# A graph attention kernel: normalised x stored transposed and loaded for the projections, square root moved, edges in step order

## The chip, the core and the metric

The kernel runs on one core of a Trainium2 chip. TensorE (PE) multiplies matrices, VectorE (DVE), ScalarE (ACT) and GpSimd (POOL) work on tiles in the on-chip memory, and SyncE (SP) issues DMAs; ACT and POOL can issue DMAs too. Each engine runs its own instructions in order and waits on semaphores. The metric is the device time in microseconds (us). Times come from one profiled execution, of 6481.61 us; the median of three runs is 6482.27 us.

## What is computed

x has 6250 rows of 256, and src and dst are 200000 edges, sorted by dst. The layer adds three branches of the layer-normalised x:

```python
def gat_layer(x, W, a_l, a_r, b, src, dst, num_nodes):
    z = (x @ W).reshape(num_nodes, heads, d)
    e = el[src] + er[dst]                      # el, er: z times a_l, a_r, summed per head
    e = jnp.where(e > 0, e, NEG_SLOPE * e)
    ex = jnp.exp(e - segment_max(e, dst)[dst])
    alpha = ex / segment_sum(ex, dst)[dst]
    return segment_sum(z[src] * alpha[:, :, None], dst) + b
```

It runs twice, with two heads of 128 and then one of 256. Beside it there is an attention of 8 heads of 32 without softmax between rows (queries, keys and values by Wqkv, keys and queries normalised by the root of their sum of squares, sums of products of keys with values over all rows), and after both a mixture of 8 experts.

## The kernel before

Nodes lie in 50 tiles of 128 rows, edges in 13 x 128 tiles of 128 (a table of 128 x 1664 numbers). The stages follow one another with a barrier between. Engines synchronise by semaphores whose names the text gives.

**First stage** (`first_stage`, L161). SP loads x and the edges, and stores the edges' numbers as floats (L290), a copy of dst shifted by one entry (`window`, L291 to L293, loaded back at L303), three tables of src for the softmax (L305, L307), zeros for `er` (L308, L311), and x as `xtab` (6.4 MB, L314). DVE works out at which step each tile of edges is summed (`tile_of`), the statistics of x, and the first edge of each node (L425 to L435: POOL gathers a row of dst for each of 50 tiles at L264 in groups of 10 with two buffers, DVE compares them). ACT and PE run the loop of z over the tiles: normalise (L522), transpose (L473), copy xT (L527), project (L481), copy z to `zs` (L534), which SP stores to `ztab` (L320). After that, POOL has gathered the edges in step order (L271), DVE subtracts the first node (L449), PE transposes (L500) and DVE copies (L452, L453), one tile of 13 at a time, and PE and ACT transpose the weights of the projections (L507, L559).

**Softmax** (`edge_softmax`, L562, once per layer, a and b). First block: 98 units of 2048 edges. SP loads the low bits of src (L631), ACT the high ones (L610), DVE builds one-hot masks (L702), PE multiplies them with the node terms (L649, L652), DVE reduces (L707). Rows 0 and 32 of the tile `far` are set to one by DVE (L670). Second block: PE transposes the values (L741), DVE copies them (L761), scans them for the maximum per node (L771), and ACT takes exp (L805) and stores it (L807). Third block: POOL gathers the stored weights by tile (L825), PE transposes (L835), DVE copies them to T["ex"] (L842).

**First gather** (`gather_and_sum`, L899). 1616 steps in 50 rounds of 32 and a tail. In each step POOL gathers 128 rows of z (L879; the copy of 32 indices, L870, comes once a round ahead of step 24, and waits with the gathers until ACT has freed a half of the ring of 16 rows), ACT scales them by the weights (L967), PE multiplies with a one-hot matrix into one of two PSUM buffers (L1013), and DVE adds that to the node tile (L1106). DVE also makes one-hots for eight steps at a time (L863). Between the steps each round takes one tile of x through the attention, at steps written out by hand as `n ==` in each engine's program: ACT normalises x (L977, step 4), PE transposes (L1053, 9), ACT copies xT (L982, 12), PE projects (L1058 at 14, L1063 at 17), DVE adds the bias (L1135 at 15, L1138 at 18), squares and sums (19, 20), ACT takes the root (L985, 23), DVE the reciprocal (26) and the query (27), keys at 30 and 31; in the next round PE sums keys with values every fourth step (L1023) and the side sums at step 6 (L1031, added by DVE at 7).

The second projection, the second softmax, the second gather with its mix (w_ names) and the experts follow. The same gather code runs in the second gather.

Helpers: `gated` waits on a semaphore from a register, `ch.link` waits until the instruction before it has finished.

## Time and profile before

| | before |
|---|---|
| median of three runs | 6482.27 us (6482.05 to 6482.45) |
| profiled execution | 6481.61 us, its span 6479.6 us |
| busy share of the span | PE 80%, DVE 57%, POOL 51%, ACT 41% |
| first stage | 0 to 197 us |
| softmax a | 199 to 638 us |
| first gather | 639 to 2851 us |
| second projection, softmax b | 2852 to 3245 us |
| second gather | 3246 to 5285 us |
| experts, to the end | to 6480 us |

An engine that is busy much is not by that the bound of a stage: what counts is which wait ends last in it. The stages are separated by barriers, so each can be read by itself, and what leaves the path of one stage leaves the span.

### The profile page before, as it was taken

Reading aid. Unit: us, or ns where it says so; the run is one execution under the profiler, and the core shown is the slowest. Engines: PE = TensorE matmul, PEld = TensorE weight load, DVE = VectorE, ACT = ScalarE, POOL = GpSimd, SP = SyncE. Lnnn points to the kernel's source line nnn. Section 1 sums busy time; section 2 is a strip of 40 time slices with the busy share of each in tenths; the row PEclk is TensorE's granted clock in tenths of the full one; section 3 lists DMA queues with packets and bytes.
Section 4 is the critical chain, followed back from the end, with each engine's and each line's share of the span. In section 5 each row is a group of like instructions: output and inputs, shape, how many; then the busy total and the mean of one; then the engine's idle time right before and its main releaser. Section 6 shows DMA issues by size and latency. Waiting matters only on the chain. (4 is left out here: it accounts for less than half of the span.)

```text
span 6479.6 us, 139542 instructions
## 1 busy us (share of the span) xinstructions
PE 5192.4 (80%) x32853; PEld 3578.8 (55%) x32853; DVE 3683.6 (57%) x7448; ACT 2666.7 (41%) x6829; POOL 3327.4 (51%) x3578
## 2 busy tenths in 40 slices
PE   4693778877887787766678888888888859999999
PEld 3692333333333333336556566656666628888888
DVE  5686666666666666657766656556566562222222
ACT  4000444444444444431045555555555523333333
POOL 4401677777777777733077777777777740000000
PEclk8795899999999999988889999999999969999999
DMA  6551333333333333326533333333333340000000
GB/s 214 127 183 58 99 105 101 102 104 104 101 103 104 103 101 104 104 71 183 174 110 114 114 114 114 114 114 114 114 114 115 114 143 5 5 6 6 5 6 6
DMA packets 292582, 631.35 MB, mean 97 GB/s; under 512 B 80902, under 2 KB 159505, under 8 KB 292410
## 3 DMA queue, kind: packets, MB, share of 16 engines
q0 software_dynamic: 162080, 431.46, 23.6%
q1 hardware_dynamic: 116410, 195.02, 9.1%
q10 hardware_dynamic: 14048, 4.37, 0.6%
q8 instruction: 18, 0.29, 0.0%
q14 instruction: 26, 0.21, 0.0%
HBM read 582.31 MB, written 48.27 MB: 97 GB/s over the span
## 5 line engine op out<-in xcount | busy, mean ns | idle before, releaser
L879 POOL DMA_INDIRECT g_row<-ztab,g_idx x1616 | 1540.8, 953 | 512.5 <-issue 484.9
L879 POOL DMA_INDIRECT w_row<-ztab,w_idx x1616 | 1531.6, 948 | 485.9 <-issue 428.2
L1013 PE MATMUL g_ps<-g_scaled,g_onehot 128*128 128x258 f32 x3232 | 1116.8, 449 | 455.3 <-DVE acc L1106 304.6
L1338 PE MATMUL w_ps<-w_scaled,w_onehot 128*128 128x257 f32 x3232 | 1123.0, 440 | 350.4 <-ACT w_scaled L1270 234.3
L1013 PEld LDWEIGHTS g_ps<-g_scaled,g_onehot 128*128 128x128 f32 x3232 | 564.4, 205 | 1188.6 <-ACT g_scaled L967 594.9
L1270 ACT ACTIVATE w_scaled<-w_row,ex 128x256 f32<-128x256 f32 x1616 | 813.2, 508 | 871.5 <-DMA w_row<-ztab,w_idx 863.9
L1414 DVE TENSOR_TENSOR acc<-acc,w_ps 128x257 f32 x1616 | 682.2, 422 | 764.8 <-PE w_ps L1338 689.7
L1106 DVE TENSOR_TENSOR acc<-acc,g_ps 128x258 f32 x1616 | 683.9, 423 | 717.7 <-PE g_ps L1013 516.3
L967 ACT ACTIVATE g_scaled<-g_row,ex 128x128 f32<-128x128 f32 x3232 | 986.4, 389 | 190.7 <-DMA g_row<-ztab,g_idx 108.7
L1338 PEld LDWEIGHTS w_ps<-w_scaled,w_onehot 128*128 128x128 f32 x3232 | 527.6, 202 | 679.6 <-ACT w_scaled L1270 543.6
L1710 DVE SCALAR_TENSOR_TENSOR acc<-f_pY,f_wt,acc 128x256 f32 (+1 forms) x400 | 175.4, 480 | 842.8 <-PE f_pY L1845 842.8
L1773 ACT ACTIVATE f_h<-f_pH,f_add,f_mul 128x256 f32<-128x256 f32 x800 | 407.8, 560 | 561.2 <-PE f_pH L1824 561.2
L1023 PE MATMUL g_pK<-g_KF,g_vpad 128*97 128x512 f32 (+1 forms) x800 | 483.0, 691 | 2.9 <-DVE g_KF L158 2.9
L1325 PEld LDWEIGHTS w_qY<-KVS,w_QT 128*128 128x128 f32 x3136 | 394.8, 191 | 29.4 <-ACT w_QT L1290 18.0
L1325 PE MATMUL w_qY<-KVS,w_QT 128*128 128x33 f32 x3136 | 386.5, 268 | 0.0
L1824 PE MATMUL f_pH<-f_h,f_w 128*128 128x256 f32 x1600 | 381.8, 381 | 0.6
L1824 PE MATMUL f_pH<-f_xT,f_w 128*128 128x256 f32 x1600 | 379.9, 380 | 0.9 <-ACT f_xT L1779 0.9
L1845 PE MATMUL f_pY<-f_wo,f_h 128*128 128x256 f32 x1600 | 380.5, 381 | 0.0
L1824 PEld LDWEIGHTS f_pH<-f_xT,f_w 128*128 128x128 f32 x1600 | 304.9, 191 | 42.9 <-issue 1.3
L1845 PEld LDWEIGHTS f_pY<-f_wo,f_h 128*128 128x128 f32 x1600 | 300.0, 190 | 47.1 <-issue 8.3
L1824 PEld LDWEIGHTS f_pH<-f_h,f_w 128*128 128x128 f32 x1600 | 300.1, 190 | 45.7 <-issue 6.9
L1311 PE MATMUL w_qT<-ident,w_QF 128*128 128x128 f32 x1764 | 283.8, 286 | 12.2 <-DVE w_QF L158 11.6
(418 smaller groups left out, 6380.2 us busy)
## 6 DMA issues: line engine op xcount, KB each, us to landing
l_loa<-src_lo_d SPq DMA_DIRECT2D x98, 512.0 KB
l_lob<-src_lo_d SPq DMA_DIRECT2D x98, 512.0 KB
g_row<-ztab,g_idx POOLq DMA_INDIRECT x1616
w_row<-ztab,w_idx POOLq DMA_INDIRECT x1616
xtab<-acc SPq DMA_DIRECT2D x1, 6400.0 KB, 28.1
ztab<-zs SPq DMA_DIRECT2D x50, 128.0 KB, 1.7
g_x<-xtab SPq DMA_DIRECT2D x50, 128.0 KB
ztab<-z_zs SPq DMA_DIRECT2D x50, 128.0 KB
```

The costliest lines, as they stand in the source:

```text
L879: pool.indirect_dma_start(G[n][:, :], None, ztab, bass.IndirectOffsetOnAxis(ap=idx[:, slot, first + n:first + n + 1], axis=0)).then_inc(s_ ...
L967: ins = act.activation(GS[:, m, h * w:h * w + w], G[m][:, h * w:h * w + w], ACT.Copy, scale=T["ex"][:, bass.ds(at + n, 1), h])
L1013: pe.matmul(ps[n % NB][:, :], OH[:, m, :], GS[:, m, :], start=True, stop=True).then_inc(s_mm, 1)
L1023: pe.matmul(pK[h % 4][0:rows, :], values, KF[:, h % KEPT * MAIN:(h % KEPT + 1) * MAIN], start=False, stop=False, skip_group_check=True).th ...
L1106: dve.tensor_tensor(to, to, ps[n % NB][:, :], ALU.add).then_inc(s_add, 1)
L1270: act.activation(GS[:, m, 0:C], G[m][:, :], ACT.Copy, scale=T["ex"][:, bass.ds(at + n, 1), 0]).then_inc(s_gs, 1)
L1325: mm = pe.matmul(flat[:, h * V1:(h + nh) * V1], QT[:, g % 3, c % 4, :], rhs, start=False, stop=c == CH - 1, skip_group_check=True)
L1338: pe.matmul(ps[n % NB][:, :], OH[:, m, :], GS[:, m, :], start=True, stop=True).then_inc(s_mm, 1)
L1414: dve.tensor_tensor(to, to, ps[n % NB][:, :], ALU.add).then_inc(s_add, 1)
L1773: ins = act.activation(h[:, e % 2, c, :], p[e % 2][:, c, :], ACT.Relu, bias=add[:, layer, k:k + 1], scale=mul[:, layer, k:k + 1])
L1824: mm = pe.matmul(p[e % 2][:, m, :], w[:, e, c, m * P:m * P + P], h_of(c), start=c == 0, stop=c == 1)
L1845: mm = pe.matmul(pY[e % 2][:, u, :], h2[:, e % 2, c, u * P:u * P + P], wo[:, e, c, :], start=c == 0, stop=c == 1)
```

## The change

The first stage stores the transposed normalised x that it makes for z as a table `ntab`, one more store per tile, and the first gather loads it where it loaded x; its normalisation, transposes and copy of xT are gone. In the first gather the hand-written steps move (side sums 6 to 5, projections 14 and 17 to 8 and 11, norms 19 and 20 to 13 and 14, root 23 to 25, reciprocal and query to 28). The edge tables are kept in the order of steps from the first stage on: the edges are gathered by POOL ahead of the row tiles, transposed two tiles at a time in the middle of the z loop, and every table for the softmax is made from them. `window` and its load are replaced by two small copies within the chip. The softmax then runs over 101 units, takes its rows of ones from memory, transposes values in groups of four tiles, and turns the weights back on PE and ACT with no third block.

```diff
-UNITS = (ET + UA - 1) // UA
+UNITS = (STEPS + UA - 1) // UA
...
+        ntab = dram("ntab", ((TOK + 1) * P, C), F32)
...
                 pool.wait_ge(s_tiles, 1)
-                pool.wait_ge(s_dw, 5 * 16)
+                pool.wait_ge(s_dw, 2 * 16)
+                for j in range(JT):
+                    off = bass.IndirectOffsetOnAxis(ap=T["tile_of"][:, j:j + 1], axis=0)
+                    for name, rows_of in (("dst", dst_rows), ("src", src_rows)):
+                        pool.indirect_dma_start(rows_of[:, j * P:j * P + P], None, D[name].rearrange("(t e) -> t e", e=P), off).then_inc(s_ge, 16)
                 for k in range(NT):
...
+                        sp.wait_ge(s_xt, i * 2 + (u + 1))
+                        sp.dma_start(ntab[bass.ds(i * (2 * P) + u * P, P), :], xT[:, u, :, :].rearrange("p c n -> p (c n)")).then_inc(s_nt[u], 16)
                         sp.wait_ge(s_zc, i * 2 + (u + 3))
                         sp.dma_start(ztab[bass.ds(i * (2 * P) + u * P, P), :], zs[:, u, :]).then_inc(s_zd[u], 16)
...
+                for k in range(JS):
+                    a, b = 2 * k, min(2 * k + 2, JT)
+                    dve.wait_ge(s_m, k + 1)
+                    for part, to in enumerate((T["src_of"], T["dst_of"])):
+                        dve.tensor_copy(to[:, :].rearrange("p (r j) -> p j r", j=JT)[:, a:b, :], pp[k % 2][:, 0:b - a, part, :]).then_inc(s_r, 1)
...
                 turn(0, 0)
+                pairs(0, K)
+                for k in range(JS):
+                    pe.wait_ge(s_l, 1)
...
+                            mm = pe.transpose(pp[k % 2][:, j % 2, a, :], rows_of[:, j * P:j * P + P], ident[:, :])
+                    mm.then_inc(s_m, 1)
+                pairs(K, PAIRS - 1)
...
+                def neighbours():
+                    act.wait_ge(s_ge, 2 * JT * 16)
+                    act.dma_start(dx[1:P, 0:1], dx[0:P - 1, COLS:COLS + 1]).then_inc(s_b, 16)
+                    act.dma_start(dx[0:P - 1, COLS + 1:COLS + 2], dx[1:P, 1:2]).then_inc(s_b, 16)
...
-                def transposed(j, u):
+                def transposed(j, u, stored=None):
+                    if stored is not None:
+                        gated(act, "act", s_nt[u], stored * 16)
                     act.wait_ge(s_t, j + 3)
...
+                    for row in (0, 32):
+                        sp.dma_start(far[row:row + 1, :, :].rearrange("a r e -> a (r e)"), D["ones"].rearrange("(a e) -> a e", a=1)).then_inc(s_ones, 16)
...
-                    for row in (0, 32):
-                        dve.memset(far[row:row + 1, :, :], 1.0).then_inc(s_rows, 1)
...
+                            for j in range(a, b):
+                                mm = pe.transpose(px[n % 2][:, j - a, :], vP[0][h][:, j * P:j * P + P], ident[:, :])
+                            mm.then_inc(s_xm, 1)
...
-                        act.dma_start(D["ex"][h].rearrange("(p c) -> p c", c=COLS), vP[0][h][:, :]).then_inc(s_exd, 16)
-                        act.wait_ge(s_exd, h * 17 + 17)
...
+                            act.wait_ge(s_xm, n + 1)
+                            act.copy(T["ex"][:, :, h].rearrange("p (r j) -> p j r", j=JT)[:, a:b, :], px[n % 2][:, 0:b - a, :]).then_inc(s_xr, 1)
...
-                        if n == 23:
+                        if n == 25:
                             act.wait_ge(s_n2, i + 1)
...
-                    if n == 6:
+                    if n == 5:
                         gated(pe, "pe", s_kf, i * 9 + 2)
...
-                        if n == 9:
-                            pe.wait_ge(s_xs, i + 1)
+                        if n == 8:
+                            gated(pe, "pe", s_xl, i * 16 + 16)
                             gated(pe, "pe", s_sum, i + 2)
...
-                        if n == 14:
-                            gated(pe, "pe", s_xt, i + 1)
                             for c in range(2):
                                 mm = pe.matmul(pQ[:, :], xT[:, c, :], wqkv[:, c, 0:2 * C], start=c == 0, stop=c == 1)
...
-                        if n == 17:
+                        if n == 11:
...
-                    if n == 26:
+                    if n == 28:
                         dve.wait_ge(s_rt, i + 2)
...
-                    if n == 27:
+                    if n == 28:
                         gated(dve, "dve", s_qs, i * 16 + 16)
```

## Rows read from the trace of the kernel before

**Rows 1.** Tiles g_row, w_row: ns min/median/max, first and last start.
```profile
L879 POOL DMA_INDIRECT g_row<-ztab,g_idx x1616: 940/946/1194, 640.3 to 2835.7; - x180
...
L879 POOL DMA_INDIRECT w_row<-ztab,w_idx x1616: 942/946/1175, 3247.3 to 5273.9; - x180
```

**Rows 2.** Waits, whole span: who waited for whom, us in total, times, longest.
```profile
POOL g_idx L870 <- ACT g_scaled L967: 133.6, 49, 7.7
...
ACT g_rt L985 <- DVE g_nrm L1145: 421.0, 49, 8.6
```

**Rows 3.** Groups by line, 1022.37 to 1064.82: busy us, mean ns, idle before them.
```profile
L1013 PE MATMUL g_ps<-g_scaled,g_onehot 128*128 128x258 f32 x64 | 21.0, 429 | 9.5 <-DVE acc L1106 7.1 <-ACT g_scaled L967 2.2 <-issue 0.2
...
L1106 DVE TENSOR_TENSOR acc<-acc,g_ps 128x258 f32 x33 | 14.0, 423 | 13.4 <-PE g_ps L1013 9.3 <-DVE acc L1106 1.9 <-DVE g_nrm L1149 0.8
```

**Rows 4.** Timeline of DVE in that round: start, us, operation, idle before it.
```profile
1029.83 0.42 DVE L1106 TENSOR_TENSOR acc<-acc,g_ps 128x258 f32 x1 [1.63 <-PE g_ps L1013]
...
1062.68 0.42 DVE L1106 TENSOR_TENSOR acc<-acc,g_ps 128x258 f32 x1 [2.15 <-PE g_ps L1013]
```

**Rows 5.** First stage: ACT and SP timelines, landing of the z stores, one window.
```profile
83.08 0.37 ACT L534 COPY zs<-p_Z 128x256 f32<-128x256 f32 x1 [34.66 <-DMA ztab<-zs]
...
110.25 0.38 ACT L534 COPY zs<-p_Z 128x256 f32<-128x256 f32 x1
...
110.61 0.37 ACT L527 COPY xT<-p_T 128x256 f32<-128x256 f32 x1
...
110.80 0.33 SPq L320 DMA_DIRECT2D ztab<-zs  x1
...
111.78 0.37 ACT L534 COPY zs<-p_Z 128x256 f32<-128x256 f32 x1
...
DMA to landing us min/median/max: 1.7/1.7/3.2
...
0.00:83.00 83.00, 9.91 (x78) 7.41 (x78) 50.62 (x112) 6.66 (x16) 29.78 (x47) 0.82 0.93 312
```

**Rows 6.** Timeline of ACT: first and last of eight copies of transposed weights.
```profile
188.73 0.37 ACT L559 COPY wqkv<-p_w 128x256 f32<-128x256 f32 x1 [33.94 <-PE p_w L507]
...
196.78 0.37 ACT L559 COPY wproj<-p_w 128x256 f32<-128x256 f32 x1 [0.78 <-PE p_w L507]
```

**Rows 7.** Timeline of DVE: the compare loop's first operation and the one behind it.
```profile
93.51 1.49 DVE L428 TENSOR_TENSOR ends<-ex,node 128x1280 f32<-128x1280 f32 x1
...
149.05 0.41 DVE L431 TENSOR_SCALAR e_equal<-e_equal 128x50 f32<-128x50 f32 x1
```

**Rows 8.** Groups by line, DVE, 199 to 222: the one-row memsets.
```profile
L670 DVE MEMSET l_fara<- 1x8192 bf16 x2 | 13.8, 6885 | 3.5 <-issue 3.5
```

**Rows 9.** Timelines of SP: loads of one unit each, merged, in either layer.
```profile
258.56 169.95 SPq L631 DMA_DIRECT2D l_loa<-src_lo_d  x59
...
2982.54 180.08 SPq L631 DMA_DIRECT2D l_lob<-src_lo_d  x96
```

**Rows 10.** Timelines of DVE and PE: copies of transposed values, first layer.
```profile
525.72 0.29 DVE L761 COPY l_P00a<-m_pt0a 128x128 f32<-128x128 f32 x1
...
536.65 3.62 DVE L771 TENSOR_TENSOR_SCAN m_Fa<-starts,l_P00a 128x1664 f32<-128x1664 f32 x1
...
526.06 0.48 PE L741 MATMUL m_pt0a<-ident,l_vala 128*128 128x128 f32 x1 [7.12 <-DVE l_P00a L761]
526.34 0.42 PE L741 MATMUL m_pt1a<-ident,l_vala 128*128 128x128 f32 x1
```

**Rows 11.** Timelines of ACT and DVE: last Exp, last copy of ex, both layers.
```profile
597.13 1.59 ACT L805 ACTIVATE l_P01a<-l_P01a 128x1664 f32<-128x1664 f32 x1 [28.71 <-DVEq L799]
...
637.75 0.43 DVE L842 COPY ex<-x_pa 128x256 f32<-128x256 f32 x1 [2.07 <-PE x_pa L835]
...
3216.06 1.59 ACT L805 ACTIVATE l_P00b<-l_P00b 128x1664 f32<-128x1664 f32 x1 [38.19 <-DVEq L799]
...
3244.89 0.29 DVE L842 COPY ex<-x_pb 128x128 f32<-128x128 f32 x1 [1.47 <-PE x_pb L835]
```

More of the change, by code:

```diff
@@ L218, in first_stage @@
         s_zd = [sem(f"p_z_stored{u}") for u in range(2)]
+        s_nt = [sem(f"p_xT_stored{u}") for u in range(2)]
         rows = E // COLS
@@ L749, in _ @@
                             pe.transpose(pc[:, 0:1], rows_[:, 3, d:d + P], ident[0:1, 0:1]).then_inc(s_mr, 1)
+                            if d == 0 and h:
+                                weights(h - 1)
+                    weights(H - 1)
                 @block.vector
@@ L846 @@
+                        act.activation(vP[0][h][:, :], vP[0][h][:, :], ACT.Exp).then_inc(s_exp, 1)
+                        for n in range(h * per, h * per + per):
+                            _, a, b = groups[n]
+                            act.wait_ge(s_xm, n + 1)
+                            act.copy(T["ex"][:, :, h].rearrange("p (r j) -> p j r", j=JT)[:, a:b, :], px[n % 2][:, 0:b - a, :]).then_inc(s_xr, 1)
+                    act.wait_ge(s_xr, len(groups))
 RING = 16
```

335 lines of the change are left out of this document (152 added, 183 removed).

## The prediction

> **What bounds the kernel now.** I first compared the two gather stages, which hold two thirds of the span, by the first and last of their row gathers on POOL. Both issue 1616 gathers with a median of 946 ns. The second stage needs 3247.3 to 5273.9, 2026.6 us, or 1.254 us a gather: that is POOL's own pace, and 32 gathers (one round of the loop) take 40.1 us. The first stage needs 640.3 to 2835.7, 2195.4 us, 168.8 us more for the same gathers [rows 1]. So in the first stage something other than POOL sets the pace. The view of waits says where it shows: once in each round POOL stands before its copy of indices until ACT has scaled rows, 133.6 us in 49 waits, and ACT stands 421.0 us, up to 8.6 us a time, before its square root, until the norms of DVE are there [rows 2]. That looks as if the square root were the bound. One round taken alone (42.45 us from one xT copy of ACT to the next) says otherwise. PE's sums of rows are 21.0 us busy and idle 9.5 us ahead of them, of which 7.1 us for DVE's additions and only 2.2 us for ACT; DVE's 32 additions were late 9.3 us for PE, 1.9 and 0.8 us for DVE itself and never for a row [rows 3]. PE and DVE hand each other two PSUM buffers in turn, and whoever has extra work makes the other wait: DVE stood 1.63 us for the addition behind the first projection (step 14) and 2.15 us for the one behind the side sums (step 6) [rows 4]. Rows lie ready; the PE and DVE pair is the bound of this stage.
>
> In the first stage the chain is another: ACT stood 34.66 us until 83.08 for a store of z that was queued behind the 6.4 MB of xtab, then ran one tile per 1.5 us to 154.79 (188.73 less its idle 33.94), then all waited for DVE to bring the edges into step order, and eight transposes of weights followed to 197.15 [rows 5, 6]. The softmax stages are one engine after the other, so what leaves them leaves the time.
>
> **Softmax: rows of ones.** DVE's two one-row memsets are 6885 ns each with 3.5 us of idle before them in the first layer; 17.3 us in all, and the second layer shows the same two rows [rows 8]. They become two DMAs of SP that run beside DVE's 6 us of preparation. Two DMAs of 16 KB must land in that cover; the stores of 128 KB here land in 1.7 us [rows 5]. Without the cover they would cost that 1.7 us. Gain 17.3 x 2 = 34.6.
>
> **Softmax: three more units.** The units now run over steps (1612) and not edges (1563): 101 for 98. Each unit has one load of SP: 59 start and end within 169.95 us in the first layer, 96 within 180.08 in the second, each issue 0.33 [rows 5, 9], so a unit takes 169.62 / 58 = 2.92 and 179.75 / 95 = 1.89 us. 3 x 2.92 = 8.8 and 3 x 1.89 = 5.7 us, together +14.5. The path is DVE and the loads of indices in turn, so nothing hides it.
>
> **Softmax: transposes in fours.** In the first layer 26 copies of 128x128 stand between 525.72 and the scan at 536.65, 10.9 us. PE starts transposes 0.28 us apart (526.06, 526.34) [rows 10]. Eight groups in which PE's 0.28 x 4 is the slower half, with two made ahead, come to about 7 us: gain 4, in the second layer with half of them 2. Bounds 0 and 8.
>
> **Softmax: the third block goes.** It stores the weights, gathers them by tile and transposes them. From the end of the last Exp (597.13 + 1.59 = 598.72) to the last copy (637.75 + 0.43 = 638.18) it takes 39.5 us; in the second layer 3216.06 + 1.59 = 3217.65 to 3244.89 + 0.29 = 3245.18, 27.5 us [rows 11]. In its place PE transposes 13 tiles at 0.28 = 3.6 us and ACT copies in groups: a 128x256 copy takes 0.37 us [rows 5], so a group of 512 some 0.6 us, hidden by the next transposes but for the last. About 4.5 us remain. The weights of the first head go beside the second head's scans; of them only the transposes are in PE's queue ahead of the second head's backward carry, 13 x 0.28 = 3.6 us against a scan of 3.6 us and more. Gain 35 + 23 = 58. Bounds: 53, if each strided copy took twice as long, and 60. No row shows ACT writing every 26th word. The rows of PE reading every 26th word of the values show 0.28 us from one to the next [rows 10], no more than a tile takes. The Trainium skill, page SBUF - State Buffer, section Door 1: The DMA port swizzle, says that accesses which each cross into a new 16-byte line pay a penalty. By that rule the tail of each layer would be ACT's and some 2 us longer, 4 us in the sum.
>
> **First stage: the stores of xT.** Each turn now stores 128 KB of xT besides the 128 KB of z, on the same SP queue. ACT may not overwrite xT[u] before the store of two tiles earlier landed. Chain: zs ends at 110.25 + 0.38 = 110.63, SP starts the z store at 110.80, 0.33 us [rows 5]; the xT store follows about 0.15 later at 111.28 and lands 1.7 us on, 112.98, or 2.35 us after zs. Then come xT copy, normalisation and zs: 110.61 to 112.15 is 1.5 us [rows 5]. That is 3.9 us per two tiles, 1.95 a tile, where now 1.5 are taken: 48 tiles x 0.45 = +22. Bounds 0 (the landing is hidden) and +50 (landings double in the fuller queue). The Trainium skill, page DMA: Bandwidth & Descriptors, section Anatomy of one DMA - SWDGE (gpsimd) path, puts a fixed 2.0 us and bytes / 436e3 on a DMA, 2.3 us for 128 KB. By that figure it would be 4.5 us per two tiles, and +36; the landing of 1.7 in the rows is what the sum takes.
>
> **First stage: edges in step order.** POOL's 26 gathers of edges go ahead of its 50 gathers of row tiles, the window store and its load back go, the three index stores move from SP to ACT. Less is queued ahead of xtab: the window, its load and the index stores are 2.9 MB by their shapes, 9 us at the 312 GB/s of the first 83 us [rows 5]. SP now waits for a store and load of the block numbers before xtab, in which the queue runs dry for some 3 us, so I count 6: ACT goes on at about 77.5 for 83.08. PE's transposes of edges move into the middle of the z loop: seven groups at 4 x 0.28 us with latency, +9.5 us, and the five DMAs that ACT issues about +2. Then z ends at 77.5 + 48 x 1.95 + 11.5 = 183, the weights' eight transposes take (196.78 + 0.37 - 188.73) = 8.4 us and a wait of 1 us [rows 6]: 192. DVE has its own chain: the compare loop of row tiles took 93.51 to 149.05, 55.5 us, set by POOL's 30 late gathers [rows 7]; in the new order it starts behind the edges' copies, at about 128, and ends with 5 us of `ends` behind it at about 188. The later of both is 192, against 197.15: gain 5, taken as 4. Bounds: gain 19 (DVE's chain alone, stores hidden), loss 23.
>
> **First gather: what moves.** Removed: the normalisation and the xT copy on ACT and two transposes on PE, 0.3 us a round, DVE's work stays as it was. The first projection moves from step 14 to 8, the second from 17 to 11, the side sums one step forward, DVE's norm work from 19/20 to 13/14, square root from 23 to 25, its users to 28. For ACT alone the gain is its two waits, but they hide no bound: ACT's rows were not what DVE waited for. For the pair I count: the projection at 8 stands beside DVE's one-hot of 1.22 us, which fell elsewhere, so 1.2 of the 1.63 us gap goes; the transposes 0.3; the second projection now lies directly behind the key sums of step 11, and the gap before addition 12 grows by 0.7; bundling reciprocal and query at 28 costs 0.45, since a key sum at 27 no longer hides under them. Net -0.35 us a round, 50 rounds: gain 17. Bounds: -2.3 a round (42.45 down to POOL's 40.1), gain 115; and +2.9, should nothing that moved find cover. The likeliest value is near the present round because the work of the pair is the same [rows 3].
>
> **Sum.** 34.6 - 14.5 + 6 + 58 + 4 + 17 = 105. The profiled execution took 6481.61 us (span 6479.6), the median of the runs is 6482.27, so the two are the same. Forecast 6482 - 105 = 6377.
>
> **Rivals.** (a) POOL becomes the bound: ACT leads by eleven steps, the clumps of PE and DVE even out over sixteen slots, and the round falls to POOL's pace. For it: POOL's pace is only 2.3 us below the round, and DVE idles 12 us in a round of 42.45 [rows 3]. Against: none of that idle time was a wait for ACT. It gives 6482 - 88 - 115 = 6279. (b) The stores of xT hold ACT for longer: a tile takes 2.5 us and more, first stage 23 us slower than now; 6482 - 105 + 27 = 6404. (c) Slower than before: projections, side sums and three key sums all fall in steps 3 to 11, and DVE's norms in 12 to 14. With only two PSUM buffers between, PE works while DVE stands and then the reverse. All that moved is 1.9 + 1.0 us of PE and about as much of DVE; unhidden it makes the round 2.9 us longer, 145 us, and 6482 - 88 + 145 = 6539. It decides from 88 / 50 = 1.8 us a round. (d) The change does not do what it says: strided copies or the DMAs of ones prove slow and the softmax keeps half its gain, 6420.
>
> **How the numbers follow.** Forecast 0.52, (a) 0.20, (b) 0.12, (c) 0.07, (d) 0.05, others 0.04. The range 6265 to 6430 takes in (a), (b) and (d) and the bounds of the first stage, and leaves out (c). A measurement of this kernel can tell about 0.2% from no change. Faster by more: 0.90, within: 0.03, slower: 0.07.
>
> **What would show it.** Right: no third block after the Exp, next stage 4 to 5 us after it; one memset of `far`; softmax units 101 at the same pace; g_row gathers from first to last in about 2178 us with the index copy still late once a round, though ACT's square root waits no more; z tiles 1.95 us apart with ACT held by ntab. Wrong: g_row in under 2110 us, or over 2250; ACT's z loop at 1.5 us a tile; copies of ex above 1 us each.

## The result, and the profile after

The changed kernel takes 6536.51 us in the median of four runs (6532.1 to 6544.6), the kernel before 6482.16 beside it: a ratio of 1.0085, 95% interval 1.0072 to 1.0099. It is slower by 54 us, where 105 us less were forecast. The profiled execution took 6544.6 us (span 6542.9), 63 us more than that of before. All ratios here are of executions in the faster state of the chip; of four with three PSUM buffers, below, two were in the slower one.

First the two gathers, by their tiles (duration min/median/max in ns, first and last start), which answer to [rows 1]:

```profile
L898 POOL DMA_INDIRECT g_row<-ztab,g_idx x1616: 940/946/1009, 598.6 to 2902.9; - x180
...
L898 POOL DMA_INDIRECT w_row<-ztab,w_idx x1616: 942/946/1149, 3297.8 to 5324.7; - x180
```

The first gather starts 41.7 us earlier and needs 2304.3 us for 2195.4: 109 us are lost there. The second needs 2026.9, as before. The view of waits, whole span (total, times, longest), answers to [rows 2]:

```profile
ACT g_scaled L986 <- PE g_ps L1022: 1270.6, 200, 26.8
...
DVE acc L1110 <- PE g_ps L1022: 617.7, 620, 3.3
...
PE g_ps L1022 <- DVE acc L1110: 344.2, 423, 3.9
...
POOL g_row L898 <- ACT g_scaled L986: 295.8, 137, 5.4
...
ACT g_rt L995 <- DVE g_nrm L1149: 46.3, 49, 1.0
```

ACT's wait of 421.0 us before the square root has fallen to 46.3. In its place ACT waits for PE ahead of the rows: ACT wasn't the bound, it only stands elsewhere. POOL now waits for ACT, ACT for PE, and PE and DVE for each other.

By stage, from the same first and last operations in the timelines of both kernels (forecast from the prediction's terms, minus is faster):

| stretch | before | after | difference | forecast |
|---|---|---|---|---|
| first stage, to the first scatter of `er` | 198.95 | 193.75 | -5.2 | -4 |
| softmax a, scatter to first reduction | 33.3 | 26.8 | -6.5 | -17.3 |
| softmax a, units, to the first transpose | 286.0 | 294.7 | +8.7 | +8.8 |
| softmax a, transposes, to the forward scan | 18.4 | 14.1 | -4.3 | -4 |
| softmax a, end of last Exp to first gather | 41.6 | 7.2 | -34.4 | -35 |
| first gather, first start to last end | 2196.3 | 2305.3 | +109.0 | -17 |
| to the end of the second projection | 120.3 | 124.6 | +4.3 | 0 |
| softmax b, to first reduction | 33.9 | 29.6 | -4.3 | -17.3 |
| softmax b, units, to the first transpose | 185.8 | 194.3 | +8.5 | +5.7 |
| softmax b, transposes | 9.3 | 6.6 | -2.7 | -2 |
| softmax b, end of last Exp to second gather | 29.7 | 7.2 | -22.5 | -23 |
| second gather's end to the end | 1204.8 | 1217.3 | +12.5 | 0 |

The stretches left out (both scans with their exponentials, the second gather) differ by 0.3 us at most. Three terms missed: the first gather, the rows of ones, and the experts, which the change doesn't touch. The units of the second layer cost 2.8 us more than forecast, and the 4.3 us in the second projection weren't looked into.

**The gather by steps.** In DVE's timeline each round has 32 additions (L1110). From one start to the next, averaged over 47 rounds (of the loop's 49, without the first and the last), the round went from 43.29 to 45.41 us, 2.12 x 49 = 104 us. By groups of eight steps:

| us | 0-7 | 8-15 | 16-23 | 24-31 | round |
|---|---|---|---|---|---|
| before | 13.06 | 9.86 | 10.32 | 10.05 | 43.29 |
| after | 13.22 | 12.81 | 9.07 | 10.30 | 45.41 |

Steps 8 to 15, into which both projections and the norms moved, are 2.95 us longer; steps 16 to 23, which they left, only 1.25 shorter. DVE's timeline of steps 12 to 15 in one round shows where:

```profile
1046.76 0.42 DVE L1110 TENSOR_TENSOR acc<-acc,g_ps 128x258 f32 x1 [1.67 <-PE g_ps L1022]
1047.10 0.42 DVE L1142 TENSOR_TENSOR g_qkv<-g_pQ,bq 128x256 f32<-128x256 f32 x1
1047.69 0.42 DVE L1110 TENSOR_TENSOR acc<-acc,g_ps 128x258 f32 x1 [0.17 <-issue]
1048.03 0.68 DVE L159 TENSOR_TENSOR g_KF<-g_KF,g_numbers 128x512 f32<-128x512 f32 x1
1048.63 0.69 DVE L1145 TENSOR_TENSOR g_sqk<-g_qkv 128x512 f32<-128x512 f32 x1
1050.08 0.42 DVE L1110 TENSOR_TENSOR acc<-acc,g_ps 128x258 f32 x1 [0.76 <-DVE g_sqk L1145]
1050.42 0.68 DVE L1147 TENSOR_REDUCE g_nrm<-g_sqk 128x16 f32<-128x512 f32 x1
...
1052.09 0.42 DVE L1110 TENSOR_TENSOR acc<-acc,g_ps 128x258 f32 x1 [0.49 <-issue]
```

Step 13 takes 2.39 us (1047.69 to 1050.08; 0.94 before) and step 14 takes 2.01. The features (0.68), the squares (0.69) and a gap of 0.76 lie one behind the other, and the gap's releaser is DVE's own squares.

**The clock.** The windows over the whole gather, before, then after (length, busy us and instructions of PE, PEld, DVE, ACT, POOL; then PEclk, DMA share, GB/s):

```profile
640.00:2836.00 2196.00, 1736.39 (x5320) 820.53 (x5320) 1436.07 (x3273) 1026.03 (x3368) 1550.57 (x1666) 0.92 0.36 102
```

```profile
599.00:2903.00 2304.00, 1799.50 (x5218) 864.82 (x5218) 1445.66 (x3271) 977.53 (x3265) 1538.46 (x1666) 0.87 0.33 97
```

PE has 102 matmuls fewer and is 63 us longer busy. TensorE's granted clock is 2.4 or 1.2 GHz; the mean share fell from 0.92 to 0.87. The profile records each stretch at 1.2 GHz; those between the first addition and the last gather add up to 352 us before and 556 after, and the sums for other kernels below are taken the same way.

**The softmax.** The two memsets of 6885 ns are gone, but DVE then waits for the loads of src_lo (timeline of SP, ACT and DVE at the start of softmax a):

```profile
192.99 0.40 ACTq L643 DMA_DIRECT2D terms<-elr  x1
197.41 0.55 SPq L659 DMA_DIRECT2D l_fara<-ones_d  x2
197.78 26.28 ACTq L641 DMA_DIRECT2D l_fara<-far  x12
198.37 25.38 SPq L665 DMA_DIRECT2D l_loa<-src_lo_d  x7
214.47 0.75 DVE L734 TENSOR_SCALAR l_picka<-l_loa,l_owna 128x2048 bf16<-128x2048 bf16 x1 [10.30 <-DMA l_loa<-src_lo_d]
```

The load issued at 198.37 is there at 214.47. In the kernel before the same store was issued at 198.20, but the memsets held the loads back until 221.02, and DVE then found the first one landed without a wait:

```profile
221.02 14.34 SPq L631 DMA_DIRECT2D l_loa<-src_lo_d  x7
...
226.25 1.42 DVE L702 TENSOR_SCALAR l_picka<-l_loa,l_owna 128x2048 bf16<-128x2048 bf16 x2
```

So the memsets had covered the time of the store.

### The profile page after: what moved, and what is told of

Same layout as the page of the kernel before. It is cut to its first block and busy times, and to the rows that moved or that the text cites. A ratio compares the mean times of both kernels' runs of the same rounds, so it can differ in the third digit from the quotient of the medians.

```text
span 6542.9 us, 139934 instructions
## 1 busy us (share of the span) xinstructions
PE 5259.7 (80%) x33138; PEld 3641.0 (56%) x33138; DVE 3666.9 (56%) x7386; ACT 2627.2 (40%) x6743; POOL 3280.4 (50%) x3539
## 5 line engine op out<-in xcount | busy, mean ns | idle before, releaser
L1022 PE MATMUL g_ps<-g_scaled,g_onehot 128*128 128x258 f32 x3232 | 1147.4, 463 | 501.6 <-DVE acc L1110 344.2
L986 ACT ACTIVATE g_scaled<-g_row,ex 128x128 f32<-128x128 f32 x3232 | 972.9, 388 | 1281.6 <-PE g_ps L1022 1270.6
L1022 PEld LDWEIGHTS g_ps<-g_scaled,g_onehot 128*128 128x128 f32 x3232 | 602.5, 215 | 1206.5 <-issue 619.3
L1110 DVE TENSOR_TENSOR acc<-acc,g_ps 128x258 f32 x1616 | 682.8, 423 | 805.1 <-PE g_ps L1022 617.7
L1032 PE MATMUL g_pK<-g_KF,g_vpad 128*97 128x512 f32 (+1 forms) x800 | 511.4, 728 | 2.8 <-DVE g_KF L159 2.8
```

The lines of the kernel that those rows point to most:

```text
L986: ins = act.activation(GS[:, m, h * w:h * w + w], G[m][:, h * w:h * w + w], ACT.Copy, scale=T["ex"][:, bass.ds(at + n, 1), h])
L1022: pe.matmul(ps[n % NB][:, :], OH[:, m, :], GS[:, m, :], start=True, stop=True).then_inc(s_mm, 1)
L1032: pe.matmul(pK[h % 4][0:rows, :], values, KF[:, h % KEPT * MAIN:(h % KEPT + 1) * MAIN], start=False, stop=False, skip_group_check=True).th ...
L1110: dve.tensor_tensor(to, to, ps[n % NB][:, :], ALU.add).then_inc(s_add, 1)
```

## The experiments

Theory: in the first gather what moved lengthens the round by where it lies. Rivals: what was added costs (loads of xT, a lower clock by itself); the late square root holds ACT; or the side sums do it. All kernels are edits of the changed kernel, and ratios are to the kernel before.

**A ladder from the old slots to the new.** The first kernel puts every slot back (the lines are cut to the step numbers, and the comments, which are not in the code, stand for lines left out):

```diff
-                    if n == 5:   # side sums; their addition 6
+                    if n == 6:   # addition 7
-                        if n == 8:   # first projection; addition 9
+                        if n == 14:  # addition 15
-                        if n == 11:  # second projection; addition 12
+                        if n == 17:  # addition 18
-                    if n == 13:  # squares; sums and maximum 14
+                    if n == 19:  # sums and maximum 20
-                        if n == 25:  # ACT's square root; reciprocal 28, query 28
+                        if n == 23:  # reciprocal 26, query 27
```

> The changed kernel with every slot of the first gather back where it was before (side sums 6/7, projections 14/17 with their additions 15/18, norms 19/20, square root 23, its users 26/27); xT still comes from ntab. Theory (the round is lengthened because projections, their additions and the norms share steps 8 to 15 with two key sums, and PE and DVE have only two PSUM buffers between them): steps 8 to 15 fall from 12.82 us a round to about 9.9, 16 to 23 rise from 9.09 to about 10.3, the round from 45.95 to about 43.4 us, 125 us over 50 rounds, 6536 - 125 = 6410. Rival 1 (what was added costs: the load of xT, the DMA traffic, a lower clock): the round stays at 45.9, 6530 and more. Rival 2 (the new place of the square root holds ACT): also about 6410 here, and root_late tells it apart.

Measured 6442.67 us, 0.9939 (0.9922 to 0.9956). The round is 43.46 us, nearly that of before, and steps 8 to 15 take 9.89. The load of xT, and what it saved on ACT and PE, are worth no more than the 0.17 us a round between the two.

Next, one part at a time goes to its new place. `root_late` moves only the square root and its users (its 10.48 and 10.73 us for steps 24 to 31, and the 45.95 a round above, compare with 10.05, 10.30 and 45.41 in the table of groups):

> As old_slots, but the square root stays at step 25 and its users at 28. Theory: only steps 24 to 31 change by the 0.25 us a round that the comparison of the two traces shows (10.48 against 10.73), 12 us: about 6422. Rival 2 (the late square root holds ACT, and with it the rows that PE needs): as slow as the changed kernel, 6500 and more. A third view (ACT's wait before the square root was a bound of the kernel before, as the change supposes): faster than old_slots by over 20 us.

6480.82 us, 0.9994 (0.9984 to 1.0003): 38 us more, not 12.

`proj_late` also has the side sums at step 5:

> The changed kernel with only the projections, their additions and the norms back at 14/17, 15/18 and 19/20; side sums stay at 5/6, square root at 25, users at 28. Theory: steps 8 to 15 give back 2.9 us a round, 16 to 23 cost 1.2 more, net 1.7 x 50 = 85: about 6450, down to 6435 if the lighter steps let the pair run ahead. Rival (the side sums beside the features at step 5 are the cost): no more than 20 us, 6515.

6462.55 us, 0.9965 (0.9953 to 0.9978): the early side sums gain 18 us here.

`first_early` moves the first projection to 8 besides, `norms_late` the second to 11 too, and the changed kernel has the norms at 13/14 as well:

> The changed kernel with norms at 19/20 and the second projection back at 17, its addition at 18; the first projection stays at 8/9. Theory: the second projection behind the key sums of step 11 costs 0.85 us a round more than at 17, where it hid beside the one-hot: a further 42 us off norms_late, 6446; what is then left over proj_late (6462) is the first projection alone, 8/9 for 14/15, forecast at 0 to +0.9 us a round, so between 6446 and 6500. My prediction had counted a gain of 1.2 us a round for this piece, which would give 6400.

> The changed kernel with only the norms of q and k back at steps 19 and 20; both projections stay early. Theory (each moved piece costs by what it lay beside): in the changed kernel step 13 takes 2.39 us for 0.94 before, which comes back; steps 19 and 20 take 3.32 for 3.81, which is paid again: net 0.96 x 50 = 48 us, and some of the half-clock time goes too: 6536 - 48 = 6488. If the clock alone were the cause, the move of DVE work alone would change little: 6525 and more.

| kernel | moved to its new place | us | step | round | step x 49 |
|---|---|---|---|---|---|
| old_slots | nothing | 6442.67 | | 43.46 | |
| root_late | square root, its users | 6480.82 | +38 | 44.37 | +45 |
| proj_late | side sums | 6462.55 | -18 | 44.15 | -11 |
| first_early | first projection | 6396.99 | -66 | 42.82 | -65 |
| norms_late | second projection | 6444.31 | +47 | 43.57 | +37 |
| changed kernel | norms of q and k | 6536.51 | +92 | 45.41 | +90 |

First_early has a ratio of 0.9876 (0.9862 to 0.9889), norms_late 0.9947 (0.9933 to 0.9961). The kernel before took 6484.88 us beside the first three of the table and 6478.70 beside the next two, so by ratios the first projection gives 58 us, by the rounds 65; no sign changes. First_early lay under the 6446 to 6500 that was expected for it, near the 6400 of the prediction's own term; norms_late lay 44 us under its 6488. Two parts of the change gain and three lose. The norms alone are more than the whole loss. DVE's timeline of norms_late shows the same four steps without them:

```profile
985.90 0.42 DVE L1110 TENSOR_TENSOR acc<-acc,g_ps 128x258 f32 x1 [1.67 <-PE g_ps L1022]
986.24 0.42 DVE L1142 TENSOR_TENSOR g_qkv<-g_pQ,bq 128x256 f32<-128x256 f32 x1
986.84 0.42 DVE L1110 TENSOR_TENSOR acc<-acc,g_ps 128x258 f32 x1 [0.17 <-issue]
987.18 0.68 DVE L159 TENSOR_TENSOR g_KF<-g_KF,g_numbers 128x512 f32<-128x512 f32 x1
987.77 0.42 DVE L1110 TENSOR_TENSOR acc<-acc,g_ps 128x258 f32 x1
988.50 0.42 DVE L1110 TENSOR_TENSOR acc<-acc,g_ps 128x258 f32 x1 [0.31 <-PE g_ps L1022]
```

Steps 13 and 14 take 0.93 and 0.73 us for 2.39 and 2.01: with the norms they are 2.73 us longer. At 19 and 20 both steps take 3.81 us with the norms. Without them, in the changed kernel, there are two cases: in 7 of 47 rounds they take 1.11 and 0.75 us, in the other 40 step 19 alone takes 2.36 to 2.57. The clock divides them without exception: in the 7 rounds step 19 lies at 2.4 GHz, in the 40 records at 1.2 GHz cover over 1.7 us of it. PE's timeline of the changed kernel shows it in the round of above:

```profile
1052.79 0.70 PE L1022 MATMUL g_ps<-g_scaled,g_onehot 128*128 128x258 f32 x2 [1.31 <-ACT g_scaled L986]
1054.33 1.56 PE L1022 MATMUL g_ps<-g_scaled,g_onehot 128*128 128x258 f32 x4 [0.84 <-ACT g_scaled L986]
1055.68 1.91 PE L1032 MATMUL g_pK<-g_KF,g_vpad 128*97 128x512 f32 x2
...
1060.71 1.02 PE L1032 MATMUL g_pK<-g_KF,g_vpad 128*97 128x512 f32 x2
```

Two matmuls of the same shape take 1.91 us at one place and 1.02 at the next; a record at 1.2 GHz runs from 1055.16 to 1058.57. Ahead of it PE stood still for 1.31 us and once more for 0.84. The view names ACT, but these are the sums of steps 17 and 18, which need the buffers of steps 15 and 16, and DVE adds those only at 1052.09 and 1053.63, behind the norms. In 39 of 47 rounds a record at 1.2 GHz begins in step 15 or 17; in norms_late, where PE doesn't stand still in steps 14 and 15, none begins between steps 3 and 20.

So the norms' 1.84 us a round are two things. At the full clock they cost 2.73 us at 13 and 14 and 3.81 - 1.86 = 1.95 at 19 and 20: 0.8 us for the place. Another 1.2 us are what steps 19 and 20 take above 1.86 (3.07 on average), at the lower clock behind the norms; the other steps give 0.15 back.

**The side sums alone.**

> The changed kernel with only the side sums back at 6 and their addition at 7. Theory: steps 0 to 7 took 13.31 us for 13.06 before, so 0.25 x 50 = 12 us come back: 6524. Rival (the side sums are the cost): 80 us and more, 6455.

6534.02 us, 1.0073 (1.0056 to 1.0090): nothing in this setting. What a slot is worth depends on the others.

**Two PSUM buffers.**

```diff
-        H, L, NB, KEPT = 2, "a", 2, 4
+        H, L, NB, KEPT = 2, "a", 3, 4
-        numbers = pb("g_numbers", [P, 512], ctx)
+        numbers = t("numbers", [P, 512])
```

> The changed kernel with three PSUM buffers for the sums of rows instead of two; the one bank that this takes is freed by moving the table of numbers and doubled keys to SBUF. Theory (PE and DVE are bound to each other by two buffers): the clumped projections and norms then overlap, DVE's idle time of 15.9 us a round falls by 4 us or more, the round from 45.9 to about 41 to 42, where POOL's 40.1 is near: about 6320. Rival (PE's own work or its clock sets the pace, buffers do not matter): the round stays above 45, 6500 and more.

> Control for three_sums: two buffers, but the table of numbers and doubled keys in SBUF. Theory: DVE's operations keep their durations within 0.05 us, the round stays within 0.5 us of 45.9, 6510 to 6560. If operands in SBUF disturb POOL's issues or slow DVE, it is slower than that, and three_sums has to be read against it.

(Left out: with three buffers PE also waits for the addition three steps back in place of two.) The control (second edit alone) took 6478.29 us, 1.0005 (0.9991 to 1.0020), 58 less than the changed kernel. The four runs with three buffers lie far apart, 6514.15, 6563.92, 6614.29 and 6634.65 us; the ratio of 1.0094 (1.0055 to 1.0133) is that of the two faster ones, and by these two it can't be told from the changed kernel. The round of 41 to 42 us that was expected from the third buffer is 46.22, and the control lay under its range. The groups of POOL in the gather, changed kernel and then control, show that the control changes more than it should:

```profile
L898 POOL DMA_INDIRECT g_row<-ztab,g_idx x1409 | 1332.9, 946 | 659.0 <-issue 392.4 <-ACT g_scaled L986 266.5
L889 POOL COPY g_idx<-src_of 128x32 int32 x44 | 9.6, 219 | 0.1
```

```profile
L898 POOL DMA_INDIRECT g_row<-ztab,g_idx x1444 | 1539.4, 1066 | 433.6 <-issue 398.8 <-ACT g_scaled L986 27.4 <-POOL g_idx L889 7.4
L889 POOL COPY g_idx<-src_of 128x32 int32 x45 | 28.7, 638 | 0.2
```

The mean gather takes 1066 ns for 946 and the copy 638 for 219. Most gathers still take 0.95 us; some 9 of 32 take 1.1 to 2 us, and of these 421 in 47 rounds 375 overlap one of DVE's operations that now read the table in SBUF (features or one-hots), of the other 1083 only 377. POOL hardly ever waits for ACT, its own pace becomes 44.4 us a round, and every round of the control took that (44.28 to 44.48). The Trainium skill, page SBUF — State Buffer, section SBUF: two separate sides, tells of a port pair that a VectorE operation with two inputs in SBUF and a GpSimd operation that reads SBUF lock against each other. The trace agrees: the second input of features and one-hots moved from PSUM to SBUF, and POOL's copy, which reads SBUF, took three times as long. The control is faster all the same, with 338 us at 1.2 GHz for 556; why a slower POOL goes with that wasn't tested. With three buffers (the run of 6563.92) PEclk fell further, to 0.85, and the records show 696 us at 1.2 GHz. So this pair doesn't settle whether a third buffer would help; that needs a bank freed in another way, and wasn't tried.

**The root's place or its users.**

> As first_early (first projection at 8, second at 17, norms at 19/20, side sums at 5), but the square root back at 23 and its users at 26 and 27. root_late cost 38 us over old_slots. Theory (the late root with both users in step 28 costs 0.45 us a round of DVE, seen in steps 26 to 28, and the rest in steps 22 and 23): the same comes back here, 6397 - 38 = 6359. Rival (the loss in root_late was the half-clock time of TensorE and not the place of the root): within 10 us of 6397.

6315.39 us, 0.9748 (0.9732 to 0.9764), 82 less than first_early.

> root_early (6315) with ACT's square root at 25, but its users left at 26 and 27. If the shared step 28 is the cost of the late root (and what it does to the clock), this stays within 15 us of 6315. If ACT's order is the cost (six rows are scaled behind the root, not eight), it is near first_early, 6397.

6311.59 us, 0.9744 (0.9728 to 0.9761): the same. In this setting, where ACT takes the root is worth nothing. (In root_early ACT waits 599.7 us before its square root, more than the 421.0 of the kernel before, and the kernel is 2.5% faster.) What costs is that reciprocal and query share step 28 (1.81 us, for 0.75 with them at 26 and 27, while step 26 rises by 0.7). That is 0.35 us a round, 17 us; the other 65 came with less time at the lower clock. Windows over the gather of first_early, then of root_early:

```profile
617.00:2771.00 2154.00, 1705.82 (x5220) 820.12 (x5218) 1420.53 (x3268) 975.86 (x3249) 1539.69 (x1650) 0.91 0.35 103
```

```profile
616.00:2679.00 2063.00, 1620.33 (x5219) 771.26 (x5219) 1414.76 (x3267) 988.81 (x3247) 1529.43 (x1650) 0.96 0.37 108
```

PE does the same matmuls in 85 us less of busy time; its time at 1.2 GHz is 379 us in the one and 171 in the other. In the changed kernel the same edit:

> The changed kernel with only the square root back at step 23 and its users at 26 and 27. Theory (the late root costs its 0.45 us of a shared step 28 and, through when ACT scales its rows, part of the half-clock time): 38 to 82 us come back, as in the two pairs so far, 6455 to 6498. Rival (its cost hangs on the norms being at 19/20, where ACT has to wait for them; with the norms at 14 the root is never late): only the 0.45 us a round, 22 us, 6514.

6483.40 us, 1.0006 (0.9996 to 1.0016): 53 less, and the time at 1.2 GHz fell from 556 to 348 us. By the steps alone it would be 17, and not even that shows (table below).

**The clock by itself.**

```diff
+                        if n == 22:
+                            gated(pe, "pe", s_qv, i * 2 + 4)
+                        if n in (22, 24, 26, 28):
+                            pe.matmul(pQ[:, 0:C + H], OH[:, n % RING, :], GS[:, n % RING, :], start=True, stop=True)
```

> The changed kernel with four more matmuls a round, copies of the row sum of steps 22, 24, 26 and 28 whose result nobody reads, 1.9 us of PE a round where DVE is the slower of the two. If TensorE's clock falls because it idles in these steps, the time at the lower level falls under the 556 us of the changed kernel and the kernel gains up to 45 us. If it falls because of the dense steps before, the time at the lower level rises and the kernel loses 20 to 100 us.

6516.89 us, 1.0060 (1.0043 to 1.0077). With 196 matmuls of 128x258 more, PE's time at 1.2 GHz fell to 471 us and the kernel was 20 us faster (13 us of it in the gather), though the two intervals (1.0043 to 1.0077, and 1.0072 to 1.0099) overlap a little. By steps, the records at 1.2 GHz in 29 to 31, which follow on these places, are gone (0.7 us a round before), those from step 15 to 20 fell from 3.9 us a round to 3.3, and those in steps 0 to 7 stayed (6.0 and 6.1). It agrees with idling in the sparse steps as a cause of the lower clock, not with dense steps; one setting doesn't make it a rule.

What the lower clock costs can be read inside one kernel, where every round runs the same program. The 47 rounds by their time at 1.2 GHz (rounds, and their mean length in us):

| kernel | 3.4 us | 6.8 us | 10.2 us | 13.7 us | 17.1 us | 20.5 us |
|---|---|---|---|---|---|---|
| before | | 45: 43.28 | 2: 43.56 | | | |
| changed kernel | | 30: 44.38 | 3: 44.47 | | 7: 46.03 | 7: 49.60 |
| norms_late | 4: 42.29 | 26: 43.21 | 12: 43.56 | 5: 46.54 | | |
| first_early | 25: 41.34 | 9: 42.06 | | 5: 44.68 | 8: 47.15 | |
| root_early | 47: 40.99 | | | | | |
| changed_root_back | | 47: 44.37 | | | | |

At a like 6.8 us the changed kernel is 1.1 us a round behind the kernel before, 54 us of the 104; the rest lies in its 14 rounds with 17.1 us and more. (A like time doesn't lie in like places: in the changed kernel a part of it falls on the key sums of step 19, before on steps 21 to 24.) First_early and root_early at a like 3.4 us differ by 0.35, just what the steps gave. Changed_root_back has no long rounds, and no shorter ones than the changed kernel at 6.8 us: its whole gain is the clock's. Longer rounds also have room for more time at 1.2 GHz, so this shows that the two go together, not what starts such a round.

**DVE's waits for itself.**

`ch.inc` lets DVE go on where `ch.link` waits, and `ch.wait` waits for that operation later:

```diff
-                        ch.link(dve.tensor_tensor(sqk[:, :], qkv[:, 0:2 * C], qkv[:, 0:2 * C], ALU.mult))
+                        ch.inc(dve.tensor_tensor(sqk[:, :], qkv[:, 0:2 * C], qkv[:, 0:2 * C], ALU.mult))
...
+                        ch.wait()
                         ch.link(dve.tensor_reduce(flat, sqk[:, :].rearrange("p (g d) -> p g d", d=DM), AX_X, ALU.add))
...
-                        ch.link(dve.tensor_copy(doubled[:, :, DM:DM + 16], kn[:, :, 0:16]))
+                        ch.inc(dve.tensor_copy(doubled[:, :, DM:DM + 16], kn[:, :, 0:16]))
```

> The changed kernel with two of DVE's waits for its own last operation moved to where they are needed: behind the squares (step 13) and behind the copy of doubled keys (step 31). Theory (issue path of DVE): step 13 falls from 2.39 to about 1.7 us, step 31 from 2.46 to 1.86, 1.3 us a round, 65 us and more with less half-clock time: 6470. Rival (PE is the bound of the clumped steps): under 20 us.

6476.98 us, 0.9993 (0.9983 to 1.0002): 60 less. DVE's timeline of step 13:

```profile
987.40 0.42 DVE L1110 TENSOR_TENSOR acc<-acc,g_ps 128x258 f32 x1 [0.18 <-issue]
987.74 0.68 DVE L159 TENSOR_TENSOR g_KF<-g_KF,g_numbers 128x512 f32<-128x512 f32 x1
988.34 0.68 DVE L1145 TENSOR_TENSOR g_sqk<-g_qkv 128x512 f32<-128x512 f32 x1
988.94 0.41 DVE L1110 TENSOR_TENSOR acc<-acc,g_ps 128x258 f32 x1
```

The gap of 0.76 is gone and the step takes 1.54 us. No other engine was asked for anything: in the program, DVE had to wait until its squares were done before it read which tile (`block_of`) the next addition goes to, and now reads it meanwhile. Step 31 fell from 2.46 to 1.86. These two steps give 1.45 us a round; the round itself fell by 1.09, from 45.41 to 44.32, as steps 5 and 7 took 1.1 more and step 19 took 0.7 less. Of the norms' price step 13 is 0.85 us a round, 42 us. The time at 1.2 GHz stayed high, 505 us: 24 of 47 rounds take 41.45 us with 3.4 us of it, 23 take 47.31 with 17.1. On the faster base, and with the same done for the sum of values at step 3:

> root_early with three of DVE's waits for its own last operation moved from right behind the operation to ahead of the one that needs it: behind the squares (step 19), the sum of values (step 3) and the copy of doubled keys (step 31). Theory (DVE's part of the bound is its issue path: the read of block_of and what surrounds it take 0.72 us ahead of each addition, and are hidden only where no such wait stands before them): the gap of 0.78 us at step 20 and the 0.62 us ahead of the one-hot of step 32 go, 1.2 us a round, 60 us. Rival (PE is what DVE waits for in the end): the gaps go and others grow by as much, under 15 us.

6280.37 us, 0.9693 (0.9677 to 0.9709): 35 less, not 60. The wait that grew says why (total, times, longest; in root_early it was 137.6 us):

```profile
ACT g_scaled L986 <- DMA g_row<-ztab,g_idx: 618.5, 1105, 2.7
```

Rows are late now; a round takes 40.21 us, POOL's own 40.1.

**Side sums in pieces.** 4, 4 and 8 matmuls behind steps 4, 5 and 6, on root_early:

> root_early with the 16 matmuls of the side sums in three pieces, 4 behind step 4, 4 behind step 5, 8 behind step 6, their addition at 7. Theory (two PSUM buffers: a long piece of PE's work in one place stalls DVE, short ones hide): step 5 takes 2.2 to 2.4 us and would fall by about 1.0 while 4, 6 and 7 rise by 0.3 together: 35 us less. Rival (DVE's own sequence is the bound in these steps, or PE's sum of work): within 10 us.

6323.45 us, 0.9761 (0.9744 to 0.9777), 8 more: step 5 fell from 2.17 to 0.97, but 4, 6, 7 and 8 rose by 1.2 together. The rival holds in what it forecast; which of its two reasons it is stays open.

**The late loads of the softmax.**

> root_early, and in both softmax layers the store of the 6400 small pieces of terms is issued behind ACT's first four loads of far rows instead of ahead of all loads. Theory (the memsets gave 8 us and not 34.6 because the loads of src_lo and far then were late behind that store, 10.3 and 13.0 us of DVE's time): most of these 23 us come back, less what the store disturbs in the first units: 12 to 23 us less than root_early. Rival (the loads are late by themselves, or because of the ones): within 5 us of root_early.

6328.03 us, 0.9763 (0.9746 to 0.9779), 13 more than root_early. The first reductions came 7.4 and 10.8 us earlier, as expected, and the units, now beside the store, took 9.7 and 21.0 us more. So the store had been in the way, and moving it only moves whom it hinders. The last kernel changes its shape (on waits_behind):

```diff
-act.dma_start(D["terms"].rearrange("(k p) c -> p k c", p=P), elr[:, :, :])
+act.dma_start(D["terms"].rearrange("(p k) c -> p (k c)", p=P), elr[:, :, :].rearrange("p k c -> p (k c)"))
```

> waits_behind (6280) with the store of terms laid out so that each partition is one piece of 800 bytes (128 pieces for 6400 of 16 bytes), and the index of the one gather that reads it turned accordingly, four small operations of DVE more in the first stage. Theory (the small pieces fill the DMA engines for some 15 us while src_lo and the far rows are waited for): from the first scatter to the first reduction 25.4 falls to about 17 us, and the second layer's 28.0 to about 17, as in terms_behind, but now the units keep their pace (294.5 and 192.8): 19 us less, 6261. Rival (the loads are slow by themselves, or it is the number of bytes): within 5 us of 6280.

6251.03 us, 0.9648 (0.9634 to 0.9661), 29 less. ACT's DMA queue (packets, MB, share of 16 engines' time) around the start of softmax a, changed kernel (192 to 226 us) and then this one (190 to 226 us):

```profile
q10 hardware_dynamic: 6438, 0.15, 55.8%
```

```profile
q10 hardware_dynamic: 182, 0.18, 1.5%
```

0.15 MB in 6438 packets had taken over half of all 16 engines' time in these 34 us. To the first reduction, counted as in the table of stages, it is now 15.1 and 17.2 us, for 25.4 and 28.0, and the units keep their pace in the first layer (295.1) and lose 3.6 us in the second (196.3). So the store's shape gives some 17 us of the 29, near the 19 expected. Another 10.6 us came from the experts, below, and were not foreseen. This version is the fastest: 3.5% under the kernel before.

## Why the prediction was wrong, point by point

- **What bounds the gather** was read rightly: PE and DVE, not ACT's wait for the square root. Moving the root did nothing (root_alone), as "they hide no bound" says. But "two PSUM buffers in turn" stays an argument: a part of DVE's share is its waits for its own operations (changed_waits), which I never priced. The groups of [rows 3] hint at it, in the 1.9 us that the additions waited for DVE's own last addition.
- **The term that failed** is "First gather: what moves", net -0.35 us a round; +2.12 were measured. Piece by piece, by the ladder: first projection -1.2 forecast, -1.33 measured; second projection +0.7, +0.75; bundling reciprocal and query +0.45, +0.35 by the steps, +0.9 with the clock (root_late); transposes and ACT's work gone -0.3, nothing measured (43.46 for 43.29); side sums one step forward, no price, -0.2; **norms from 19/20 to 13/14, no price, +1.84**. I listed the move of the norms, wrote "DVE's work stays as it was" and took the same work to have the same price anywhere. At 13 it stands behind the features and holds up the addition, 2.73 us in steps 13 and 14; at 19 and 20 it cost 1.95, and the lower clock behind the early norms took another 1.2. Without the norms the measured pieces add up to +0.28 us a round (-0.28 with the bundling by its steps alone).
- **The clock** had no term. Steps as they stand at 2.4 GHz don't give the round: about half of the +2.12 us lies in 14 of 47 rounds with 17.1 us and more at 1.2 GHz. 204 us more at 1.2 GHz came with the change, and with the root and its users back they are gone (changed_root_back, 348 us for 352), while the rounds still take 44.37 us.
- **The base**: the one round of 42.45 us was a short one; the mean is 43.29. By [rows 1] the way down to POOL's pace was 168.8 us, so the 115 of rival (a) and of the bound were too small.
- **Rival (c)** named the stretch (steps 3 to 14) and the norms, and its 6539 lies 2.5 us off. That is partly chance: it had the gather at +145 and the rest at -88, measured were +109 and -46. Two of the pieces it blamed, the side sums and the first projection, gain. It should have had far more than 0.07: the sum of unpriced pieces was one-sided.
- **Rows of ones**: 34.6 forecast, 10.8 measured. "Beside DVE's 6 us of preparation" looked at the landing of the ones alone. What came next was the load of src_lo behind the terms' 6400 pieces, whose time the memsets had covered; with the pieces reshaped, 17 us of it came back (terms_rows).
- **Units** +17.2 for +14.5: the second layer's extra units cost 2.8 us each, not 1.89. **Transposes in fours** 7.0 for 6. **Third block** 56.9 for 58.
- **Copies of ex** took 1.12 us each, which I had set as a sign against the term. The term held all the same, as ACT's chain in the timeline shows:

```profile
589.75 1.59 ACT L857 ACTIVATE l_P01a<-l_P01a 128x1664 f32<-128x1664 f32 x1 [19.40 <-DVEq L851]
592.55 1.12 ACT L861 COPY ex<-m_px0a 128x512 f32<-128x512 f32 x1 [1.20 <-PE m_px0a L789]
593.45 1.20 ACT L861 COPY ex<-m_px1a 128x512 f32<-128x512 f32 x1
594.87 1.12 ACT L861 COPY ex<-m_px0a 128x512 f32<-128x512 f32 x1 [0.22 <-PE m_px0a L789]
595.77 0.46 ACT L861 COPY ex<-m_px1a 128x128 f32<-128x128 f32 x1
```

From 591.34 to 596.23 it is 4.9 us for 4.5. By the rule of the Trainium skill that I cited there (page SBUF — State Buffer, section Door 1: The DMA port swizzle: an access that crosses into a new 16-byte line pays a penalty) I had estimated ACT's time and 2 us more per layer. The trace agrees in that the strided copies take 1.12 us, about twice my 0.6; but the tail is only 0.4 us longer than the 4.5.
- **Stores of xT**: ACT's xT copies in the z loop come in pairs, every second one held:

```profile
103.97 0.37 ACT L553 COPY xT<-p_T 128x256 f32<-128x256 f32 x1 [1.03 <-DMA ntab<-xT]
...
105.43 0.37 ACT L553 COPY xT<-p_T 128x256 f32<-128x256 f32 x1 [0.26 <-PE p_T L484]
...
107.95 0.37 ACT L553 COPY xT<-p_T 128x256 f32<-128x256 f32 x1 [1.02 <-DMA ntab<-xT]
```

3.98 us for two tiles, where 3.9 was forecast. By the figure of the Trainium skill (page DMA: Bandwidth & Descriptors, section Anatomy of one DMA - SWDGE (gpsimd) path), a fit for DMAs of POOL that I had applied to stores of SP, the estimate was 4.5; the trace decides for the landing of 1.7 us. The stage ended at 193.75, gain 5.2 for 4, partly by luck: I had ACT's transposes end last, at 192, and DVE's chain at 188; ACT's ended at 190.25 and DVE's, last, at 191.73.
- **Rivals** (a), (b) and (d) fell with the result; the floor of (a), POOL's pace, was reached by waits_behind.

## What to carry to other kernels

Price every piece that moves twice: what it lay beside, and what it will stand behind, one engine's own queue included; a piece "that stays the same work" is where a forecast is one-sided. When a covering operation goes, look for everything whose time it covered (here a store that the loads then had to share the DMA engines with), not only for what replaces it. And move hand-placed slots one at a time: this change held a gain of 66 us and a loss of 92 in one edit. With the losing parts back in place, it gains 2.5% (root_early); with waits moved behind and one store reshaped as well, 3.5%. A step timed at the full clock prices only a part of a move here: look also at what PE stands still for, and at its clock behind that.

## What the runs showed that I had not expected

- The clock: with the same 5220 matmuls, PE was busy 1705.82 or 1620.33 us in the gather, depending on where two small operations of DVE stand (both in step 28, or at 26 and 27).
- An operand in SBUF instead of PSUM: POOL's copy of 32 indices from 219 to 638 ns.
- Issue of a plain row of equal instructions: DVE's 50 statistics ahead of the experts, untouched by the change, come 0.71 us apart in the changed kernel and 0.49 before. Timelines, changed kernel, before, terms_rows:

```profile
5368.20 0.43 DVE L138 BATCH_NORM_STATS2 f_stats<-acc  x1 [0.33 <-issue]
5368.90 0.43 DVE L138 BATCH_NORM_STATS2 f_stats<-acc  x1 [0.28 <-issue]
```

```profile
5317.12 4.90 DVE L137 BATCH_NORM_STATS2 f_stats<-acc  x10 [1.25 <-PEq L83]
```

```profile
5083.78 11.29 DVE L138 BATCH_NORM_STATS2 f_stats<-acc  x23 [1.62 <-PEq L83]
```

0.22 x 50 = 11 us is most of the 12.5 that the end of the kernel lost. All kernels built on the change have the 0.71, except terms_rows, which has 0.49 again without touching that code; so none of the ladder's steps contain it. The cause stays open.
